# Graph layer with residual and layer norm: the stores of the dense rows issued by ScalarE instead of SyncE

## The edit

SyncE no longer issues the dense stores. ScalarE does, on its own hardware queue, with the same waits and the same transfer. In the first part the store of chunk s-2 stands behind ScalarE's `h1_half(s, 1)`, two operations behind its last rows of that chunk; in the second part the store of chunk s-3 stands behind `std_of(s - 2)`, ahead of the copy `c2_half(s - 1, 1)`.

```diff
@@ SyncE
-            def store_dense(c):
-                sp.wait_ge(y_ready, c + 1)
-                if c >= G:
-                    sp.wait_ge(y_ready_v, c - G + 1)
-                sp.dma_start(out[c * CN:(c + 1) * CN, :].rearrange("(p r) f -> p (r f)", p=P),
-                             YN[:, c % NYN, :, :].rearrange("p r f -> p (r f)")).then_inc(y_out[c % NYN], 16)
...
                 if 0 <= s - G - 3 < G:
                     store_agg(s - G - 3)
-                if 0 <= s - 2 < G:
-                    store_dense(s - 2)
-                if G <= s - 3 < C:
-                    store_dense(s - 3)
                 t = s - S2 + 2
@@ ScalarE
+            def store_dense(c):
+                act.wait_ge(y_ready, c + 1)
+                if c >= G:
+                    act.wait_ge(y_ready_v, c - G + 1)
+                act.dma_start(out[c * CN:(c + 1) * CN, :].rearrange("(p r) f -> p (r f)", p=P),
+                              YN[:, c % NYN, :, :].rearrange("p r f -> p (r f)")).then_inc(y_out[c % NYN], 16)
...
                     h1_half(s, 1)
+                    if s >= 2:
+                        store_dense(s - 2)
                     c2_half(s, 0)
                     roots(s)
...
                     if G <= s - 3:
                         normalise(s - 3, 4, ACT_ROWS, ACT_ROWS)
+                    if s - 2 in (G - 2, G - 1):
+                        store_dense(s - 2)
                     if G <= s - 2 < C:
                         std_of(s - 2)
+                    if G <= s - 3:
+                        store_dense(s - 3)
                     if G <= s - 1 < C:
                         c2_half(s - 1, 1)
```

## What the kernel has to compute

```python
def egnn_conv(x, src, dst, edge_attr, W_msg, W_edge, W_root, b):
    msg = x[src] @ W_msg + edge_attr @ W_edge
    agg = segment_max(msg, dst, num_segments=x.shape[0])
    agg = where(isneginf(agg), 0.0, agg)
    return agg + x @ W_root + b

c1 = leaky_relu(egnn_conv(x, ..., W1_msg, W1_edge, W1_root, b1))
c2 = leaky_relu(egnn_conv(c1, ..., W2_msg, W2_edge, W2_root, b2))
out = layernorm(x + c2)
```

## The kernel as it stood

| what | value |
|---|---|
| median of 3 runs | 1103.7 us (1103.65 to 1107.97) |
| time of the profiled execution | 1108.13 us |
| span of the profiled execution | 1106.3 us |
| busy, whole span | PE 970.9 us (88%), DVE 967.8 (87%), ACT 805.5 (73%), POOL 810.2 (73%) |
| busy from 30 to 300 us (270 us) | PE 248.82, DVE 252.23, ACT 236.04, POOL 208.50 |
| busy from 560 to 800 us (240 us) | PE 224.47, DVE 225.18, ACT 205.89, POOL 178.56 |
| busy from 800 to 1060 us (260 us) | PE 247.21, DVE 230.31, ACT 135.66, POOL 178.98 |
| granted TensorE clock, mean | 0.964 of full speed |
| DMA | 222.40 MB, mean 201 GB/s; 98 dense stores of 384 KB |

### One profiled run, no edit

How to read it: one execution, slowest core, us unless ns; L and a number is a source line. 1 busy time by engine, 2 the same in 40 slices (tenths; PEclk the granted TensorE clock), 3 DMA queues, 4 the chain that set the end, 5 groups by cost and what they waited for, 6 DMA issues and landing times.

```text
span 1106.3 us, 23753 instructions
## 1 busy us (share of the span) xinstructions
PE 970.9 (88%) x5883; PEld 710.6 (64%) x5883; DVE 967.8 (87%) x3762; ACT 805.5 (73%) x2163; POOL 810.2 (73%) x792
## 2 busy tenths in 40 slices
PE   1999999898889989889899999999979999999970
PEld 0566665565556556555666677666668888888860
DVE  5899999888898898879799999999989889998870
ACT  1899998887878888779688888888854455555541
POOL 6777777777777777777657777777725777777775
PEclk9999999999999999989999999999979999999995
DMA  5688888777787787767567777666776667766730
GB/s 152 169 245 242 246 241 234 204 225 216 205 232 202 221 225 217 220 185 209 141 206 212 208 209 211 211 205 215 227 230 174 179 194 199 196 211 190 197 113 25
DMA packets 117977, 222.40 MB, mean 201 GB/s; under 512 B 25968, under 2 KB 46390, under 8 KB 117842
## 3 DMA queue, kind: packets, MB, share of 16 engines
q1 hardware_dynamic: 92754, 184.17, 54.4%
q0 software_dynamic: 25088, 36.72, 14.4%
HBM read 135.65 MB, written 87.00 MB: 201 GB/s over the span
## 4 chain that ended last, share of the span: by engine, by line
POOL 31%; issue 27%; DVE 15%; DMA 11%; PE 10%; ACT 3%; POOLq 1%; SPq 0%; DVEq 0%; ACTq 0%
POOL YE L416 13%; POOL XG L416 10%; POOL out_rows L454 8%; DMA YE<-in_xrows,dsti 6%; DVE ST L862 4%; DVE Y L854 2%; DVE C L845 2%; DMA out_rows<-OUTR,outi 2%; DVE MV L870 2%; PE p_row L504 2%; ACT YN L690 2%; PE p_c L502 1%; PE p_c L501 1%; PE p_src L476 1%; PE p_h L476 1%
## 5 line engine op out<-in xcount | busy, mean ns | idle before, releaser
L690 ACT ACTIVATE YN<-Y,NM,RS 128x96 f32<-128x96 f32 x735 | 283.3, 461 | 12.3 <-DVE NM L879 12.2
L454 POOL DMA_INDIRECT out_rows<-OUTR,outi x196 | 199.8, 1020 | 87.1 <-issue 57.3
L416 POOL DMA_INDIRECT XG<-table,aggi x196 | 203.6, 1039 | 77.3 <-issue 69.4
L416 POOL DMA_INDIRECT YE<-in_xrows,dsti x196 | 204.7, 1044 | 59.7 <-issue 58.8
L416 POOL DMA_INDIRECT XG<-in_xrows,srci x196 | 201.0, 1025 | 62.4 <-issue 55.8
L476 PE MATMUL p_h<-XT,wr 128*96 128x512 f32 x294 | 151.1, 596 | 0.0
L862 DVE BATCH_NORM_STATS2 ST<-Y 128x6 f32<-128x96 f32 x784 | 143.9, 245 | 6.8
L914 DVE TENSOR_TENSOR_SCAN SC<-RUN,SC,p_msg 96x512 f32<-96x512 f32 x96 | 121.3, 1264 | 0.0
L845 DVE TENSOR_TENSOR C<-p_c,C 128x384 f32<-128x384 f32 x147 | 79.8, 543 | 31.4 <-ACT C L669 31.1
L504 PE MATMUL p_c<-wr,H 128*128 128x96 f32 x784 | 106.3, 280 | 0.3 <-DVE H L837 0.3
L837 DVE SCALAR_TENSOR_TENSOR H<-H 96x512 f32<-96x512 f32 x147 | 98.7, 671 | 4.5 <-ACT H L663 4.5
(11 more groups left out here) (131 smaller groups left out, 2412.7 us busy)
## 6 DMA issues: line engine op xcount, KB each, us to landing
XT<-in_xcols SPq DMA_DIRECT2D x98, 384.0 KB
out_rows<-YN SPq DMA_DIRECT2D x98, 384.0 KB
RUN<-same_run SPq DMA_DIRECT2D x98, 192.0 KB
SB<-in_src_flat SPq DMA_DIRECT2D x49, 256.0 KB, 4.5
root_src<-RT SPq DMA_DIRECT2D x49, 192.0 KB
table<-ROW SPq DMA_DIRECT2D x49, 192.0 KB, 3.9
z_dst<-HD SPq DMA_DIRECT2D x49, 192.0 KB, 3.9
agg_src<-XG SPq DMA_DIRECT2D x49, 192.0 KB, 4.1
```

Source lines behind the costliest of these rows:

```text
L416: pool.indirect_dma_start(out=to, out_offset=None, in_=rows, in_offset=bass.IndirectOffsetOnAxis(ap=idx, axis=0), bounds_check=bound, oob_ ...
L454: pool.indirect_dma_start(out=out, out_offset=bass.IndirectOffsetOnAxis(ap=outi[:, t:t + 1], axis=0), in_=OUTR[:, g % NOUT, t % Q, :], in_ ...
L690: last = act.activation(YN[:, c % NYN, r, :], Y[:, c % NY, r, :], ACT.Identity, bias=NM[:, c % NLN, r:r + 1], scale=RS[:, c % NLN, r:r + 1])
```

## On the chip

Change in run time: +0.51%.

The kernel with the change takes 1107.7 us (median of 20 runs, 1104.4 to 1114.0) against 1102.2 us (20 runs of the kernel before, 1099.7 to 1108.0). The ratio is 1.0051, with a 95% interval of 1.0037 to 1.0066: about 5.6 us slower. The profiled execution took 1112.28 us with a span of 1110.5 us, 4.2 us longer than the span before.

A forecast was written before the change was run, and what follows sets the result against it. GpSimd's gathers bound the kernel until about 530 us, VectorE's chain the second dense stage up to 826 us. From 1103.7 us, 0 for the first stage, 0 for SyncE's relief and 4.5 us for the second gave 1108.2 us, range 1102 to 1117.

The forecast's parts named there:

- the first part: Until about 530 us: 49 stores of about 0.36 us, 17.6 us, fit into ScalarE's waits; counted 0 us.
- relieving SyncE: Taking the stores off SyncE: no engine waits long for its loads of XT; counted 0 us.
- a loop through VectorE, TensorE and ScalarE that takes two steps: Second dense stage: if this loop is what stretches, the delay is 0.07 us a step over 49 steps.
- The price of a late copy: Second dense stage: issue ahead of the copy of p_row, against 0.22 us of slack, leaves about 0.14 us a step.
- How often it is paid: Second dense stage, 49 steps: 0.14 or 0.07 us a step, 3.4 to 6.9 us in all; 4.5 us taken.
- The other side: ScalarE's issue is cheaper than SyncE's, stays within 0.22 us, time stays at 1103.7 us; chance of the same 0.48.

## Afterwards

### Why the prediction was right

The forecast was 1108.2 us, 4.5 us slower than the time it started from; the change measured 1107.7 us, a ratio of 1.0051 (1.0037 to 1.0066), about 5.6 us slower. The main cause of the loss: in the second dense part (the last 49 chunks, beside GpSimd's gathers of messages) ScalarE issues the store between a square root and its copy of TensorE's result p_row, the copy is late for VectorE, which reads it and has next to no waits there (2.0 us before the change, from 560 to 825 us), and about every second step takes 5.86 instead of 5.60 us. With the store moved one operation behind the copy, on the same queue, the kernel took 1103.5 us, ratio 0.9998 (0.9985 to 1.0011). With all stores left on SyncE and a transfer of 8 KB issued by ScalarE in that place, it lost as much as with only the second part's stores moved: 1.0037 (1.0021 to 1.0052) and 1.0038 (1.0021 to 1.0054).

Point by point:

- The forecast counted nothing for the first part, because GpSimd's gathers set its pace and ScalarE waits there for late target rows. Right: with only the first part's stores moved the ratio was 0.9999 (0.9983 to 1.0014).
- It counted nothing for relieving SyncE. Right within the intervals: ScalarE's issue cost the same whether SyncE still issued all stores (1.0037) or not those of the second part (1.0038).
- It put the whole loss into the second part, in that place, and held a loop through VectorE, TensorE and ScalarE that takes two steps for possible. Right: from VectorE's first record of the output tile in that part to its last it is 277.6 us instead of 272.3, these 5.3 us are the loss, and long and short steps alternate. In the profiles of six kernels the part took 276.7 to 277.6 us with an issue ahead of the copy and 271.6 to 272.3 us without one.
- The price of a late copy was put too low by nearly half. The forecast took 0.36 us for the issue against 0.22 us of slack between copy and VectorE and got 0.14 us to be paid; a long step is 0.27 us longer. In it the starts of the square root and of the copy are 0.61 us apart instead of 0.18 or 0.19: the issue begins 0.12 us behind the square root's start, takes 0.38 us, and the copy starts 0.11 us behind its end. So the copy is 0.42 us later. It also takes 0.02 us more, and VectorE starts 0.03 us behind its end, so that 0.19 us of the slack is usable. That makes 0.25 us; the last 0.02 us is within what such rows can tell.
- How often it is paid was left open: every step (6.9 us in the sum) or half of it a step (3.4 us), with 4.5 us taken between. The loop of two steps is what the trace shows, and 0.27 us once in two steps is 0.13 us a step. Over the 45 steps in which this goes on that is 6.1 us, as much as the timelines of the two kernels differ there; 0.8 us come back in the last steps of the part, where VectorE waits 0.8 us for TensorE instead of 1.5, and 5.3 us are left.
- So the size came out in part by luck: a price too low by nearly half was set against a halving that had been applied only in part. The time came closer than the loss, too: the forecast started from a median of three runs, 1103.7 us, which twenty runs put at 1102.2. And its range, 1102 to 1117 us, also holds the time without any loss; it is the place and the loop that the experiments confirm, not the number.
- The other side was an issue that is cheaper on ScalarE than on SyncE and stays within 0.22 us. It is cheaper by little, 338 ns against 357 in the median, and far above 0.22 us.

A queue of their own neither helped nor hurt the stores: with all of them on ScalarE's queue and none ahead of the copy, the time was that of the kernel before (0.9998). The Trainium skill, page "DMA: Bandwidth & Descriptors", section "Issuing engines are not separate DMA queues", says that transfers begun by different engines run on the same DMA engines, and that issuing from several saves only the time on the sequencer, usually small beside the transfer. That no time was won agrees with it; which DMA engines carried the stores, no run here shows. Where the issue stands ahead of an operation that a busy engine waits for, that small time, 0.34 us in the median, is enough for a loss.

### What to carry to other kernels

A DMA issue was work of about 0.35 us for the engine that made it (338 ns on ScalarE, 357 ns on SyncE in the median); before moving one to a compute engine, find the operation that it will stand ahead of and who waits for that one. Put it behind the operation that feeds the bottleneck engine and ahead of one that waits anyway: here that one line, from ahead of the copy to behind it, was worth the whole 0.5%. Where engines pass work around a loop that takes two steps, look at two steps at once: the late operand showed here as steps that alternate between 5.60 and 5.86 us, not as a longer step throughout.

### What the runs showed of the hardware

- The issue on ScalarE cost the same at two sizes: 338 ns in the median for 384 KB, 346 ns for 8 KB, both over 128 partitions. The Trainium skill, page "Perfetto Trace Analysis", section "DMA Instruction — HWDGE (DVE, Sync)", says that the record of such an instruction covers the generation of its descriptors, after which the sequencer is free for the next one, and not the movement of the data. The traces agree: where the copy stands behind the issue, it starts about 0.1 us behind the end of that record (680.04 to 680.15 us), at either size.
- The issue overlapped with the operation ahead of it, but held up the one behind it. Placed ahead of the copy, it ran from 685.26 us beside the square root (685.13 to 685.42 us) and pushed the copy to 685.70; placed behind the copy in the program, its record even begins 0.07 us before the copy's (693.93 and 694.00 us), and the copy begins 0.20 us behind the square root's start, against 0.18 or 0.19 in the kernel before.
